# Compressed values in place of dummies, and a new order at an attention's head

**Trace summary.** One profiled execution on the slowest core, in us unless ns is written; L12 is line 12 of the kernel. 1 busy time (PEld: TensorE's weight loads), 2 busy tenths in 40 slices (PEclk: granted clock), 3 DMA queues, 4 the chain that ended last, 5 costly groups with the idle time before them and its releaser, 6 DMA issues.

```text
span 356.2 us, 12363 instructions
## 1 busy us (share of the span) xinstructions
PE 306.4 (86%) x4591; PEld 259.6 (73%) x4591; DVE 230.9 (65%) x655; ACT 202.8 (57%) x463; POOL 237.3 (67%) x339
## 2 busy tenths in 40 slices
PE   7487597999999999992389999999999999999881
PEld 7375375999998999992354677777777778777660
DVE  6986623433332333330499976698999999999950
ACT  3423536354444444451237797498788988888600
POOL 4377778766665656567178915278788888889720
PEclk9859989999999999997689999999999999999896
DMA  7799965478999999911800023640000000000000
GB/s 247 315 315 373 304 174 212 101 223 248 330 290 308 324 314 325 272 27 35 227 0 2 0 20 29 46 32 10 13 11 19 11 13 9 11 11 12 11 11 22
DMA packets 82327, 46.81 MB, mean 131 GB/s; under 512 B 38637, under 2 KB 80148, under 8 KB 82016
## 3 DMA queue, kind: packets, MB, share of 16 engines
q1 hardware_dynamic: 78912, 41.73, 41.4%
q0 software_dynamic: 3072, 4.25, 3.7%
q10 hardware_dynamic: 288, 0.10, 0.2%
HBM read 35.99 MB, written 10.58 MB: 131 GB/s over the span
## 4 chain that ended last, share of the span: by engine, by line
PE 34%; DVE 18%; POOL 14%; issue 11%; DMA 10%; ACT 9%; SPq 1%; POOLq 1%; DVEq 0%; ACTq 0%
PE psum L1261 32%; POOL rope L564 4%; POOL yt_rows L481 4%; DVE arena L1174 4%; DMA yt_rows<-arena 4%; DMA arena<-xs_rows 3%; DVE arena L1187 3%; POOL arena L545 2%; DMA arena<-yt_rows 2%; DVE stats L858 1%; ACT rope L793 1%; ACT arena L766 1%; DMA x<-in_L_attn_x_dram 1%; PE psum L1388 1%; POOL arena L550 1%
## 5 line engine op out<-in xcount | busy, mean ns | idle before, releaser
L1261 PE MATMUL psum<-arena 128*32 128x36 f32 (+10 forms) x3858 | 223.1, 240 | 19.2 <-ACT arena L620 6.0
L1261 PEld LDWEIGHTS psum<-arena 128*32 128x32 f32 (+3 forms) x3858 | 196.8, 145 | 38.8 <-issue 21.1
L564 POOL TENSOR_TENSOR rope<-rope,arena 128x256 f32<-128x256 f32 (+22 forms) x128 | 75.7, 616 | 21.8 <-DVE arena L1174 21.0
L481 POOL DMA_INDIRECT yt_rows<-arena x64 | 60.3, 942 | 37.0 <-issue 20.1
L976 DVE TENSOR_TENSOR arena<-arena,psum 128x224 f32<-128x224 f32 x64 | 24.8, 387 | 57.7 <-ACT arena L690 51.0
L1174 DVE TENSOR_REDUCE arena<-rope 128x4 f32<-128x256 f32 (+22 forms) x128 | 46.4, 403 | 7.8 <-ACT rope L793 7.7
L793 ACT ACTIVATE rope<-psum 128x384 f32<-128x384 f32 (+3 forms) x64 | 41.5, 649 | 16.5 <-PE psum L1261 16.3
L690 ACT ACTIVATE arena<-psum 128x224 f32<-128x224 f32 x64 | 22.9, 357 | 47.9 <-PE psum L1261 46.9
L1187 DVE STREAM_TRANSPOSE arena<-rope 128x384 f32<-128x384 f32 (+3 forms) x64 | 49.0, 767 | 0.0
L799 ACT ACTIVATE rope<-rope 128x384 f32<-128x384 f32 (+3 forms) x64 | 43.7, 682 | 2.0 <-POOL rope L564 1.8
L454 POOL DMA_INDIRECT xs_rows<-arena x32 | 31.8, 993 | 15.2 <-issue 8.5
(11 more groups left out here) (162 smaller groups left out, 358.2 us busy)
## 6 DMA issues: line engine op xcount, KB each, us to landing
arena<-in_L_ffn_w_dram SPq DMA_DIRECT2D x64, 256.0 KB
arena<-in_L_ffn_wo_dram SPq DMA_DIRECT2D x32, 256.0 KB
xs_rows<-arena SPq DMA_DIRECT2D x1, 3640.0 KB, 13.5
arena<-xs_rows SPq DMA_DIRECT2D x16, 227.5 KB, 4.9
rope<-in_c_rope_dram SPq DMA_DIRECT2D x1, 2048.0 KB, 9.3
arena<-yt_rows SPq DMA_DIRECT2D x8, 256.0 KB, 4.8
x<-in_L_attn_x_dram SPq DMA_DIRECT2D x4, 256.0 KB, 4.6
yt_rows<-arena POOLq DMA_INDIRECT x64, 5.2
```

Source lines behind the costliest of these rows:

```text
L481: pool.indirect_dma_start(yt[:, :], bass.IndirectOffsetOnAxis(ap=xg.bitcast(I32)[0:CAP, b, u % QB, D:D + 1], axis=0), ysb[0:CAP, u, :], No ...
L564: pool.tensor_tensor(sl[:, :, lo:hi], sl[:, :, lo:hi], mx[:, s % SR, b, :].unsqueeze(2).to_broadcast([P, HG, hi - lo]), ALU.subtract).then ...
L1261: return pe.matmul(out, lhsT, rhs, start=start, stop=stop, skip_group_check=True)
```

**Old kernel.**

| what | value |
|---|---|
| median of 3 executions | 360.08 us (359.88 to 362.89) |
| profiled execution | 358.04 us, its span 356.2 us |
| TensorE, matmul busy | 306.4 us (86%) |
| VectorE busy | 230.9 us (65%) |
| ScalarE busy | 202.8 us (57%) |
| GpSimd busy | 237.3 us (67%) |
| mean granted TensorE clock | 0.942 of full speed |
| TensorE clock by fortieths of the span | 9859989999999999997689999999999999999896 |

**Computes.**

```python
x = x + s * silu(moe(xn))                     # moe: top 2 of 64 experts, weighted
xn = layernorm(x)
q, k, v = rope(xn @ Wq), rope(xn @ Wk), xn @ Wv            # 16 heads of 8
ck, cv = ((k or v in blocks of 16) + pe) weighted by wk_comp, wv_comp and summed
comp = softmax over the 128 compressed keys that lie behind   @ cv
sel  = softmax over the 2 x 8 keys of the best two blocks     @ v of those
win  = softmax over a window of 32 keys                       @ v
out = (g0 * comp + g1 * sel + g2 * win) @ Wo + bo             # g = softmax(xn @ Wg + bg)
x = x + out * silu(tanh(xn @ weight @ aux1 @ aux2 + bias))
```

**Change tried.** Four things are moved. On TensorE the first set of compressed values takes the place of the four dummies ahead of the loop, and its result lies in another PSUM bank; the other three sets go to steps 5, 7 and 9, and the dummies of steps 0, 3, 4, 5 and 7 go. The wait for the selected mask leaves the scores and is put, with a wait for the first compressed values, at the selected scores. On ScalarE the silu over the first three gate groups moves from ahead of the first score copy into step 1, and the silu of the last group, with the exponential's table load, into step 2. On VectorE the copy of the positions goes ahead of the selected keys, the selected tokens and the third group of values go into the first steps, and the sums of the experts' rows of groups 1 and 2 each go one place later.

```diff
-CV_STEPS = (4, 5, 6, 7)
+CV_STEPS = (5, 7, 9)
+WORK_STEPS = (0, 3, 4, 5, 7)
...
             for g in range(NG - 1):
                 gate_tanh(g)
-            gate_outer(0, NG - 1)
...
                 if s == 0:
-
                     gate_tanh(NG - 1)
+                if s == 1:
+                    gate_outer(0, NG - 1)
+                if s == 2:
                     gate_outer(NG - 1, NG)
                     act.activation(warm[:, :], bias[:, 0, 0:1], ACT.Exp).then_inc(act_c, 1)
...
             both_choices(0)
-            both_choices(1)
             for g in range(NG):
                 ts = slice(g * G, (g + 1) * G)
                 if g == 0:
                     dve.wait_ge(g0_set, 1)
                     dve.tensor_tensor(yg[:, ts, 0, :], s0[:, ts, :], yg[:, ts, 1, :], ALU.mult).then_inc(gyv_set, 1)
-                    both_choices(2)
+                    both_choices(1)
                     dve.wait_ge(gyv_set, 1)
                 else:
+                    if g == 1:
+                        both_choices(2)
                     dve.wait_ge(gy_set, g)
...
+            dve.wait_ge(pos_mm, 1)
+            link(dve.tensor_copy(posb, psum[:, 0, 0:SELN + 1]))
             for i, blk in enumerate(blocks):
                 dve.tensor_tensor(ksel[:, :, 8 * i:8 * i + 8], k2[:, bass.ds(blk * CB, 8)].unsqueeze(1).to_broadcast([P, H, 8]),
                                   h16.unsqueeze(2).to_broadcast([P, H, 8]), ALU.mult).then_inc(selk_set, 1)
-            dve.wait_ge(pos_mm, 1)
-            link(dve.tensor_copy(posb, psum[:, 0, 0:SELN + 1]))
             selected_mask()
             dense_bias(3)
             values_gates(1)
-            for i, blk in enumerate(blocks):
-                dve.tensor_copy(xsel[:, :, 8 * i:8 * i + 8],
-                                xnT2[:, bass.ds(blk * CB, 8)].unsqueeze(1).to_broadcast([P, H // 2, 8])).then_inc(selk_set, 1)
-            values_gates(2)
+
+            def selected_tokens():
...
+                if s == 0:
+                    compressed_values(0)
+                    values_gates(2)
+                if s == 1:
+                    selected_tokens()
                 if s == 3:
                     values_gates(3)
                 if s in CV_STEPS:
-                    compressed_values(CV_STEPS.index(s))
-                if s == CV_STEPS[0]:
+                    compressed_values(CV_STEPS.index(s) + 1)
+                if s == 4:
                     selected_values()
...
-            pe.wait_ge(f_set, 2)
-            keep_warm(7, 4)
 
             def compressed_values(kb):
 
-                dst = psum[:, 6, kb * D:(kb + 1) * D]
+                dst = psum[:, 6, kb * D:(kb + 1) * D] if kb else psum[:, 7, 0:D]
                 if kb >= 1:
                     pe.wait_ge(cv_set, kb + 1)
+                    pe.wait_ge(v2_cp, 2 * NG)
                 else:
-                    pe.wait_ge(v2_cp, 2 * NG)
+                    pe.wait_ge(f_set, 2)
...
                 if j >= 1:
                     pe.wait_ge(psel_set, j)
+                else:
+                    pe.wait_ge(selm_set, 1)
+                    pe.wait_ge(selk_set, 2)
+                    pe.wait_ge(cv_set, 1)
...
-                pe.wait_ge(selm_set, 1)
                 if s >= 2:
                     pe.wait_ge(sc_cp, s - 1)
...
+            compressed_values(0)
             pe.wait_ge(kc4_set, HG)
-            pe.wait_ge(selk_set, 2)
+            pe.wait_ge(selk_set, 1)
...
-                if s < PV_AT:
-                    keep_warm(7 if s == 0 else 4, 2 if s < 2 else 1)
+                if s < PV_AT and s not in WORK_STEPS:
+                    keep_warm(4, 2 if s < 2 else 1)
...
                 if s in CV_STEPS:
-                    compressed_values(CV_STEPS.index(s))
-                if s == CV_STEPS[0]:
+                    compressed_values(CV_STEPS.index(s) + 1)
+                if s == 4:
                     selected_values()
```

More of the change, by code:

```diff
@@ L1126, in _ @@
             values_gates(1)
-            for i, blk in enumerate(blocks):
-                dve.tensor_copy(xsel[:, :, 8 * i:8 * i + 8],
-                                xnT2[:, bass.ds(blk * CB, 8)].unsqueeze(1).to_broadcast([P, H // 2, 8])).then_inc(selk_set, 1)
-            values_gates(2)
+            def selected_tokens():
+                for i, blk in enumerate(blocks):
+                    dve.tensor_copy(xsel[:, :, 8 * i:8 * i + 8],
+                                    xnT2[:, bass.ds(blk * CB, 8)].unsqueeze(1).to_broadcast([P, H // 2, 8])).then_inc(selk_set, 1)
             def gate_shift():
@@ L1144, in compressed_values @@
                 dve.wait_ge(cv_mm, kb + 2 if kb else 1)
-                pc = psum[:, 6, kb * D:(kb + 1) * D].rearrange("p (h c d) -> p h c d", c=4, d=HD)
+                pc = (psum[:, 6, kb * D:(kb + 1) * D] if kb else psum[:, 7, 0:D]).rearrange("p (h c d) -> p h c d", c=4, d=HD)
                 dve.tensor_tensor(cv[:, kb, :, :, 0:HD], pc, bm3.to_broadcast([P, HG, 4, HD]), ALU.mult).then_inc(cv_set, 1)
@@ L1184, in turn_probs @@
                 dve.wait_ge(p_set, s + 1)
+                if s == 0:
+                    dve.wait_ge(selk_set, 4)
                 if s >= TR:
```

**Effect.** The edit cost 2.3% of the run time.

The changed kernel took 368.43 us (median of 4, 366.1 to 370.3) against 359.98 us for the kernel before on the same chip: ratio 1.0228, 95% interval 1.0177 to 1.0279. It is slower by about 8 us, where 1.2 us less had been forecast. Ratios are taken over fast executions alone (those within 1.5% of the fastest of their kernel) and medians over all, so the two need not agree.

The account below looks back on a forecast made before the run. TensorE was taken to bound the projections and part of steps 5 to 9, other engines' gains at the head being slack. Savings of 0.3 + 0.84 + 0.1 = 1.2 us gave 358.9 us, range 357.0 to 361.0.

Parts of the forecast that it names:

- step 5 starts hardly sooner: Attention loop: ScalarE still owes gate pass and table load before the first exponential, so step 5 gains 0.1 us, an estimate.
- The rival that won: Loop: gate pass and table load delay steps 2 to 5 about 2 us, TensorE's clock falls: 362.5 us; slower by over 1%: 0.05.
- The residual sums: Second layer's head: VectorE adds group 0 about 2 us sooner, but TensorE gets little of it; counted as 0.3 us.
- The bound of 0.26 us: Second layer's head: behind sixteen dummy instructions on TensorE, the first token transposes can come 0.26 us sooner at most.
- Taking two dummies out where TensorE sets the pace: Loop steps 5 to 9: three compressed sets stay, three dummies become one, at 0.42 us each: 0.84 us less.

**Why the prediction was wrong.**

**The main cause.** The kernel took 368.43 us instead of 359.98 because TensorE fell to half clock for 24 us, from about 218.7 to 242.6 us, in a stretch that it bounds. With dummies put into the two waits around the fall, and nothing else undone, the clock stayed full and the kernel took 358.96 us (ratio 0.9961, interval 0.9919 to 1.0003). The stretch from the first scores to the selected transposes of step 13 then took 27.90 us instead of 37.68, against 27.33 before the change. So the half clock cost 9.8 us there, all of the loss and more.

**What made it fall.** TensorE waited 2.52 us before the scores of step 4, and the clock fell 0.5 us into the next wait, of 1.36 us behind them. The first wait comes from ScalarE's new order: the kernel before with that order alone, all its dummies in place, waited 2.30 us at the same place, fell to half clock too and took 366.54 us. With the old dummies of steps 3, 4, 5 and 7 put back into the changed kernel the wait was still 2.29 us, and it took 370.62 us. Taking the dummies out of the kernel before did nothing (360.07 us). With ScalarE's old order and these dummies both put back, the changed kernel kept its clock and took 358.46 us. With the old order and no dummies it spread from 356.05 to 369.47 us. So the order makes the fall, and in the old order the changed kernel still needs the dummies. The order alone doesn't make the whole loss: in the kernel before the half clock then lasted 7 us, and the stretch grew by 4.8 us instead of 10.35.

**How the clock came back.** From 219.64 us on TensorE was busy without a break and still had half its clock until 242.6 us, where in the kernel before with ScalarE's new order the half clock ended after 7 us. The Trainium skill says in "TensorE: Matmul & The Clock Gate", section "What's actually happening", that the throttled clock is the default state and activity releases it. The fall around the waits agrees; the way back is less direct than that, and there the measurement decides.

**The step that failed: "step 5 starts hardly sooner", put at 0.1 us.** The scores of step 5 came 12.36 us behind those of step 0 (220.34 - 207.98), where it had been 10.59 us (219.86 - 209.27): 1.8 us later. The prediction took ScalarE's new order for neutral, because the silus and the table load have to be done before the first exponential either way; it named the wait of the first selected copy and put it at nothing. But in the old place the silus had filled the time in which TensorE made the first scores. Behind the copies of these scores they left ScalarE idle for 0.81 + 0.45 + 1.24 = 2.50 us, where it had been busy for 9.91 of ten us. All that follows on ScalarE came later by about that much, and with it something that the prediction didn't follow: the last two copies of the next tile's queries, which the scores of step 4 need. The table load itself took 1.28 us. The Trainium skill has 1283 ns for such a load, and a drain of about 1380 ns beside it, in "ScalarE: Activation LUTs", section "What ACT_TABLE_LOAD costs". The trace agrees on the load and has no room for the drain, as the silu ahead ends at 215.39 us, the load runs from 215.41 to 216.69 and the query copies start at 216.81.

**The rival that won was mis-sized.** The prediction named this very way to slower: the silus and the table load behind the selected copy, steps 2 to 5 about 2 us late, TensorE without dummies, clock down. It put it at 362.5 us, 2.4 us over the kernel before, and gave slower by over 1% a chance of 5%. Steps 4 and 5 did come 2.4 and 1.8 us late, counted from step 0, but steps 2 and 3 only 0.4 and 0.0 us. The clock was the term that was off: it cost 9.8 us, and the price had no row or working behind it. Once down, the clock stayed at half through all the steps with compressed sets, where TensorE sets the pace: a set took 2.72 us instead of 1.51. The missing dummies, which this rival leaned on, were not needed for the fall, as the new order brought it with all dummies in place.

**The steps that held.** The residual sums do start VectorE sooner (counted from its first sum of the experts' rows, it added the first group to `x` 2.5 us sooner, where about 2 had been forecast), and little of it arrives: from the first residual sum to the bias sum behind the projections it took 28.55 us instead of 28.95, 0.4 us against the 0.3 forecast. The bound of 0.26 us on how much sooner the token transposes could come was a little too tight (0.36 us), as the sixteen dummy instructions ahead of them took 2.37 us and not 2.80. Taking two dummies out where TensorE sets the pace was put at 0.84 us; in the kernel before, at full clock, taking out all those of steps 0, 3, 4, 5 and 7 gave 0.57 us in the stretch. That the changed kernel with ScalarE's old order and the old dummies took 1.3 us off the stretch, near the forecast of 1.2 us, is chance: it has back the dummies that 0.84 us of the forecast stood for, and the stretch leaves out the residual sums. What gave the 1.3 us was not taken apart.

**What stays open.** How much waiting it takes isn't settled. The kernel before without its dummies waited 2.9 us in four pieces, the longest 1.2, and kept its clock; the changed kernel in ScalarE's old order waited 1.0 and 1.26 us and lost it in the profiled execution. Nor is it clear why the half clock lasted 24 us in the changed kernel, 20.5 us in the changed kernel with ScalarE's old order and 7 us in the kernel before with the new one.

**What to carry to other kernels.**

When a pass is moved within an in-order engine, look at what it did in its old place: work that waits for nothing fills a wait there, and behind work that waits it leaves the engine idle (here for 2.50 us). Then list everything that the engine makes for the others behind the new place, small copies too, and ask of each who waits for it and when; here two copies of 0.3 us each were what TensorE waited for. Dummies that keep TensorE's clock up belong where it waits: twelve of them in the waits kept the clock, four in their old places did not (their number was not varied by itself). So a change that takes dummies out and one that moves waits have to be judged together, each wait from the trace. Price a fall of the clock by the work that TensorE still has to do behind it, not by the wait that made it: here it cost 9.8 us, and the half clock lasted between 7 and 24 us.

**What was not expected of the hardware.**

The half clock outlasted its cause by far: 24 us at 0.50 with TensorE busy nearly all the time, after waits of 2.52 and 1.36 us. And one kernel, in ScalarE's old order without dummies, took 356.05 us in one execution and 369.47 us in another, at mean granted clocks of 0.947 and 0.906: near the edge, a kernel's time isn't one number.
